# Convolution weights from one product with an identity pair, and new orders of each engine's work, in a fused convolution, state-space and expert kernel

**Profiler page.** How to read it: one execution, slowest core, us unless ns; L and a number is a source line. 1 busy time by engine, 2 the same in 40 slices (tenths; PEclk the granted TensorE clock), 3 DMA queues, 4 the chain that set the end, 5 groups by cost and what they waited for, 6 DMA issues and landing times.

```text
span 777.4 us, 13476 instructions
## 1 busy us (share of the span) xinstructions
PE 702.1 (90%) x4017; PEld 412.5 (53%) x4017; DVE 579.6 (75%) x1134; ACT 479.5 (62%) x778; POOL 214.2 (28%) x167
## 2 busy tenths in 40 slices
PE   2685889999999999999999999999999999988866
PEld 1554455655655555655555555555555556454432
DVE  3234558889697887879797887878797887898644
ACT  2053547676667576667667666767667676776544
POOL 3113233324242331214242332313242322403100
PEclk9786989999999999999999999999999999999978
DMA  5000003325160705234160706143160706051633
GB/s 112 21 14 27 0 26 92 124 70 184 35 217 25 225 1 170 81 108 143 41 210 25 226 0 195 56 119 132 46 205 25 226 6 228 5 205 47 214 127 112
DMA packets 59520, 80.17 MB, mean 103 GB/s; under 512 B 5172, under 2 KB 59368, under 8 KB 59496
## 3 DMA queue, kind: packets, MB, share of 16 engines
q1 hardware_dynamic: 59496, 79.88, 32.0%
HBM read 67.80 MB, written 4.33 MB: 93 GB/s over the span
## 4 chain that ended last, share of the span: by engine, by line
PE 76%; issue 8%; DVE 7%; ACT 5%; POOL 3%; DMA 1%; ACTq 0%; SPq 0%; DVEq 0%; POOLq 0%
PE bank L1050 13%; PE bank L939 13%; PE bank L1042 12%; PE bank L974 6%; PE bank L988 6%; PE bank L982 6%; PE bank L951 5%; PE bank L1001 3%; ACT gl L548 2%; PE bank L1017 2%; POOL lnr L435 2%; PE bank L1031 2%; PE bank L960 2%; PE bank L1006 1%; DVE al L715 1%
## 5 line engine op out<-in xcount | busy, mean ns | idle before, releaser
L548 ACT ACTIVATE gl<-bank,vcol 128x472 f32<-128x472 f32 x256 | 154.9, 651 | 107.0 <-PE bank L1042 87.6
L824 DVE TENSOR_TENSOR gl<-gl,cwb 128x472 f32<-128x472 f32 x256 | 167.9, 684 | 18.6 <-DMA cwb<-cw_rows 12.6
L435 POOL TENSOR_TENSOR lnr<-lnve,nhalf 118x8 f32<-118x8 f32 x48 | 87.2, 1825 | 294.0 <-DVE lnve L699 244.4
L1050 PE MATMUL bank<-gl,w2s 128*64 128x472 f32 x512 | 126.2, 576 | 0.0
L445 POOL TENSOR_TENSOR u<-xc,u 128x472 f32<-128x472 f32 x64 | 74.3, 1189 | 185.7 <-ACT u L515 185.7
L1042 PE MATMUL bank<-ah,w1h 64*128 64x472 f32 x256 | 63.4, 491 | 21.9 <-ACT gl L548 18.9
L1042 PEld LDWEIGHTS bank<-ah,w1h 64*128 64x128 f32 x256 | 24.4, 187 | 84.4 <-ACT gl L548 63.8
L1050 PEld LDWEIGHTS bank<-gl,w2s 128*64 128x64 f32 x512 | 33.8, 136 | 58.6 <-issue 47.3
L515 ACT ACTIVATE u<-bank,bias_g 128x472 f32<-128x472 f32 x64 | 38.2, 651 | 34.4 <-PE bank L974 34.4
L744 DVE TENSOR_TENSOR dt<-bank,dt 128x472 f32<-128x472 f32 x64 | 40.0, 646 | 24.0 <-PE bank L994 21.9
L982 PE MATMUL bank<-xc,xpw 128*64 128x472 f32 x256 | 56.1, 560 | 0.9 <-ACT u L515 0.7
(11 more groups left out here) (137 smaller groups left out, 1312.5 us busy)
## 6 DMA issues: line engine op xcount, KB each, us to landing
cwb<-cw_rows SPq DMA_DIRECT2D x128, 472.0 KB, 7.7
xs<-in_x_dram SPq DMA_DIRECT2D x16, 250.0 KB
cfd<-cf SPq DMA_DIRECT2D x16, 236.0 KB, 2.2
h2d<-h SPq DMA_DIRECT2D x16, 236.0 KB, 2.3
out_dram<-acc SPq DMA_DIRECT2D x16, 234.0 KB
w1f<-in_L_ffn_W_dram SPq DMA_DIRECT2D x2, 256.0 KB
cw_rows<-cwT SPq DMA_DIRECT2D x16, 29.5 KB, 1.6
wr_s<-in_L_tok_w_real_dram SPq DMA_DIRECT2D x1, 256.0 KB, 4.2
```

Of the source, the lines that this page charges most:

```text
L435: pool.tensor_tensor(lnr[:, i, :], lnve[:, i, :], nhalf[:, :], ALU.pow).then_inc(ln_r[i], 1)
L548: act.activation(gl[e % NGL][:, half(h)], HID[h][:, 0:W], ACT.Gelu, bias=b1c[:, e:e + 1]).then_inc(gelu_done, 1)
L824: dve.tensor_tensor(gl[e % NGL][:, half(h)], gl[e % NGL][:, half(h)], cwb[:, e, h, :], ALU.mult)\
L1050: mm = pe.matmul(YB[rows(p), 0:W], w2s[:, e, :], gl[e % NGL][:, half(p)], start=False, stop=(e == E - 1))
```

**Timings so far.**

- time, median of 3 runs: 780.44 us (779.22 to 780.69)
- profiled execution: its own time, its span: 779.23 us, 777.4 us
- TensorE matmuls busy: 702.1 us, 90%
- TensorE weight loads busy: 412.5 us, 53%
- VectorE busy: 579.6 us, 75%
- ScalarE busy: 479.5 us, 62%
- GpSimd busy: 214.2 us, 28%
- chain that ended last, by engine: PE 76%, issue 8%, DVE 7%, ACT 5%, POOL 3%
- mean granted TensorE clock: 0.968

**Task.**

```python
w_eff = cos(phases)[None, None, :] * w_real - sin(phases)[None, None, :] * w_imag   # [64, 64, 16]
h = conv1d(x, w_eff)                                  # 64 sequences, 64 channels, 235 places
# two state-space blocks on layernorm(h), each token a sequence of length 1
for i in range(2):
    xs, gate = split(layernorm(h) @ in_w + in_b)
    xc = silu(xs * conv_w[-1] + conv_b)
    dt, Bm, Cm = split(xc @ xproj_w)
    dt = softplus(dt @ dtproj_w + dtproj_b)
    y  = (dt * sum(Bm * Cm) + D_param) * xc * silu(gate)
    h  = y @ out_w + out_b + h
# then 8 experts on layernorm(h), with the two largest softmax weights of a token
h = h + sum_e cw[e] * (gelu(layernorm(h) @ W1[e] + b1[e]) @ W2[e] + b2[e])
```

**Modification.** The real and the imaginary weights are loaded one above the other into 128 partitions, and the phases come in a load of their own from ScalarE's queue. One VectorE product with cosine (upper half) and sine (lower half), in two parts of 8 taps, gives `wk`; TensorE multiplies it by `fold`, an identity above a negative identity, where it transposed before. `run_steps` and the `step` functions are gone: every engine has an explicit list, in which the calls are in a new order; the loop covers six iterations and what comes ahead of it and behind it is written out. The preparation of the layer and expert weights is split into parts that stand singly in the lists. `cw_rows` has a place for each chunk, and `cw_in` waits for the product that last read its part of `cwb`. The first chunk's `conv` waits for each bank of taps, not for all three.

```diff
-        wr_s = sb("wr_s", [COUT, CIN * K])
-        wi_s = sb("wi_s", [COUT, CIN * K])
...
-        wk2 = sb("wk2", [COUT, K, CIN])
+        wri = sb("wri", [2 * COUT, CIN * K])
...
+        fold = sb("fold", [2 * COUT, COUT])
+        wk = sb("wk", [2 * COUT, K + 3, CIN])
...
-        cw_dram = nc.dram_tensor("cw_rows", [EP, W], F32)
+        cw_dram = nc.dram_tensor("cw_rows", [NCH, EP, W], F32)
...
-        def run_steps(eng, step, depth):
-            for t in range(depth + 1):
-                step(*(t - k if t >= k else None for k in range(depth + 1)))
-            with eng.Fori(1, NCH - depth) as i:
-                step(*(i + depth - k for k in range(depth + 1)))
-            for t in range(NCH, NCH + depth):
-                step(*(t - k if t - k < NCH else None for k in range(depth + 1)))
...
             def cw_in(e, c):
+                landed, free = held(16 * (c + 1)), held(2 * E * c - 2 * (E - 1 - e))
                 if e == 0:
-                    sp.wait_ge(cw_rows_in, 16 * (c + 1))
+                    sp.wait_ge(cw_rows_in, landed)
+                if not first(c):
+                    sp.wait_ge(prod_ready, free)
...
+            pool.memset(fold[:, :], 0.0).then_inc(s_fold, 1)
+            pool.affine_select(out=fold[:, :], in_=fold[:, :], compare_op=ALU.not_equal, fill=1.0,
+                               base=0, pattern=[[-1, COUT]], channel_multiplier=1).then_inc(s_fold, 1)
+            pool.affine_select(out=fold[:, :], in_=fold[:, :], compare_op=ALU.not_equal, fill=-1.0,
+                               base=-COUT, pattern=[[-1, COUT]], channel_multiplier=1).then_inc(s_fold, 1)
...
-            pool.wait_ge(conv_in, ALL_CONV)
-            pool.wait_ge(sin_ready, 1)
-            pool.tensor_tensor(wk2[:, :, :], wi_s[:, :].rearrange("o (i k) -> o k i", k=K), angle(1), ALU.mult)\
-                .then_inc(wk2_ready, 1)
...
+            act.dma_start(ph[:, :], phases.rearrange("(a k) -> a k", a=1).broadcast_to([2 * COUT, K]))\
+                .then_inc(phases_in, 16)
...
-            link(dve.tensor_tensor(wk[:, 1:K + 1, :], wr_s[:, :].rearrange("o (i k) -> o k i", k=K), angle(0), ALU.mult))
-            dve.wait_ge(wk2_ready, 1)
-            dve.tensor_tensor(wk[:, 1:K + 1, :], wk[:, 1:K + 1, :], wk2[:, :, :], ALU.subtract).then_inc(wk_ready, 1)
+            def tap_weights(h):
+                k = slice(h * K // 2, (h + 1) * K // 2)
+                dve.wait_ge(conv_in, ALL_CONV)
+                dve.wait_ge(sin_ready, 1)
+                dve.tensor_tensor(wk[:, 1 + k.start:1 + k.stop, :], wri[:, :].rearrange("o (i k) -> o k i", k=K)[:, k, :],
+                                  cs[:, k].rearrange("o (k a) -> o k a", a=1).broadcast_to([2 * COUT, K // 2, CIN]),
+                                  ALU.mult).then_inc(wk_ready, 1)
...
-            for b, taps, _ in tap_banks():
+            def tap_blocks(b):
...
+                pe.wait_ge(wk_ready, min(b, 1) + 1)
                 for j in range(taps.start, taps.stop):
                     for p in range(2):
-                        mm = pe.transpose(bank[1 + b][:, (j % 4) * 128 + p * COUT:(j % 4) * 128 + (p + 1) * COUT],
-                                          wk[:, 2 * j + 1 - p:2 * j + 3 - p, :].rearrange("o k i -> o (k i)"),
-                                          ident[0:COUT, 0:COUT])
+                        mm = pe.matmul(bank[1 + b][:, (j % 4) * 128 + p * COUT:(j % 4) * 128 + (p + 1) * COUT],
+                                       wk[:, 2 * j + 1 - p:2 * j + 3 - p, :].rearrange("o k i -> o (k i)"),
+                                       fold[:, :], start=True, stop=True)
...
-                if first(c):
-                    pe.wait_ge([cwh_ready, cwl_ready, cwl_ready][part], (JT + 3) // 4)
                 for j in range(JT):
+                    if first(c) and part < 2 and j % 4 == 0:
+                        pe.wait_ge([cwh_ready, cwl_ready][part], j // 4 + 1)
```

The start of TensorE's list, its loop and its end. The other engines' lists are written in the same way:

```diff
+            transpose_x(0)
+            tap_blocks(0)
+            tap_blocks(1)
+            tap_blocks(2)
+            conv(0, 0)
+            conv(1, 0)
+            conv(2, 0)
+            center(0, 0)
+            vector_columns()
+            input_bias()
+            time_weights()
+            turn(0, 0)
+            project_in(0, 0, 0)
+            transpose_x(1)
...
+            with pe.Fori(2, 8) as i:
+                spread_states(0, 0, i + 2)
+                spread_states(1, 0, i + 1)
+                spread_states(0, 1, i + 2)
+                spread_states(1, 1, i + 1)
+                hidden(1, i)
+                conv(2, i + 3)
+                expert_bias(i)
+                center(0, i + 3)
+                hidden(2, i)
+                project_out(0, i + 2)
+                hidden(3, i)
+                project_out(1, i + 1)
+                expert_out(0, i)
+                hidden(4, i)
+                center(1, i + 2)
+                center(2, i + 1)
+                hidden(5, i)
+                expert_out(1, i)
+                expert_out(2, i)
+                expert_out(3, i)
+                hidden(6, i)
+                turn(1, i + 2)
+                turn(0, i + 3)
+                turn(2, i + 1)
+                hidden(7, i)
+                expert_out(4, i)
+                expert_out(5, i)
+                expert_out(6, i)
+                project_in(0, 0, i + 3)
+                project_in(1, 0, i + 2)
+                transpose_x(i + 4)
+                gate(i + 1)
+                project_in(0, 1, i + 3)
+                project_in(1, 1, i + 2)
+                expert_out(7, i)
+                project_states(0, 0, i + 3)
+                project_states(1, 0, i + 2)
+                project_states(0, 1, i + 3)
+                project_states(1, 1, i + 2)
+                project_dt(1, 0, i + 2)
+                project_dt(0, 0, i + 3)
+                project_dt(1, 1, i + 2)
+                conv(0, i + 4)
+                project_dt(0, 1, i + 3)
+                expert_weights(i + 1)
+                conv(1, i + 4)
+                tokens(i)
+                hidden(0, i + 1)
...
+            hidden(6, 14)
+            expert_out(3, 14)
+            hidden(7, 14)
+            turn(2, 15)
+            gate(15)
+            expert_out(4, 14)
+            expert_out(5, 14)
+            expert_weights(15)
+            hidden(0, 15)
+            hidden(1, 15)
+            expert_out(6, 14)
+            expert_out(7, 14)
+            tokens(14)
+            hidden(2, 15)
+            expert_bias(15)
+            expert_out(0, 15)
+            hidden(3, 15)
+            expert_out(1, 15)
+            expert_out(2, 15)
+            hidden(4, 15)
+            expert_out(3, 15)
+            hidden(5, 15)
+            hidden(6, 15)
+            hidden(7, 15)
+            expert_out(4, 15)
+            expert_out(5, 15)
+            expert_out(6, 15)
+            expert_out(7, 15)
+            tokens(15)
```

The expert weights' halves on VectorE:

```diff
-                if i == 0 and first(c):
-                    scale_layer_weights()
-                if i == 1 and first(c):
-                    split_expert_weights()
...
+            turned_lo(0, 0)
+            head_lo(1)
+            expert_high()
...
+            turned_lo(1, 0)
+            expert_low()
```

More of the change, by code:

```diff
@@ new lines, in _ @@
+            load_taps()
+            load(0)
+            load_layers()
+            load_experts()
+            load(1)
+            keep_c(0)
+            load(2)
+            load(3)
+            keep_c(1)
+            keep_c(2)
+            cw_out(0)
+            cw_in(0, 0)
+            cw_in(1, 0)
+            keep_h2(0)
+            cw_in(2, 0)
+            cw_in(3, 0)
+            cw_in(4, 0)
+            cw_in(5, 0)
+            cw_in(6, 0)
+            cw_in(7, 0)
+            load(4)
@@ new lines, in _ @@
+            load(5)
+            keep_c(3)
+            cw_out(1)
+            cw_in(0, 1)
+            cw_in(1, 1)
+            cw_in(2, 1)
+            cw_in(3, 1)
+            cw_in(4, 1)
+            cw_in(5, 1)
+            keep_h2(1)
+            cw_in(6, 1)
+            store(0)
+            cw_in(7, 1)
+            load(6)
+            cw_out(2)
+            keep_h2(2)
+            cw_in(0, 2)
+            keep_c(4)
+            cw_in(1, 2)
+            cw_in(2, 2)
+            cw_in(3, 2)
@@ new lines, in _ @@
+            cw_in(4, 2)
+            cw_in(5, 2)
+            cw_in(6, 2)
+            cw_in(7, 2)
+            cw_out(3)
+            keep_c(5)
+            keep_h2(3)
+            store(1)
+            cw_in(0, 3)
+            with sp.Fori(2, 8) as i:
+                cw_in(1, i + 1)
+                cw_in(2, i + 1)
+                cw_in(3, i + 1)
+                cw_in(4, i + 1)
+                cw_in(5, i + 1)
+                cw_in(6, i + 1)
+                store(i)
+                load(i + 5)
+                cw_in(7, i + 1)
+                cw_out(i + 2)
+                keep_h2(i + 2)
+                cw_in(0, i + 2)
+                keep_c(i + 4)
@@ new lines, in _ @@
```

(243 more changed lines are left out.)

1791 lines of the change are left out of this document (1553 added, 238 removed).

**After the run.** Change in run time: +0.41%.

The changed kernel takes 781.14 us (median of 20 runs, 779.48 to 787.43), the kernel before beside it 779.03 us (20 runs, 777.38 to 780.69). The ratio is 1.0041, 95% interval 1.0028 to 1.0054: slower by 0.4%, where 760 us were forecast. It compares the means, 782.28 and 779.06 us; the medians lie 0.3% apart, since the times of the changed kernel have a long upper end. Fourteen of the 20 runs took 779.5 to 782.9 us at a mean granted TensorE clock of 0.958 to 0.963, the other six 784.3 to 787.4 us at 0.948 to 0.956. The profiled execution took 780.65 us, its span is 778.8 us.

The account below looks back on a forecast made before the run. The prediction took TensorE to bound the kernel and summed 12 us from the ramp, 5 us from the loop and 3 us from the tail to 20 us, 780.4 to 760 us, with a range of 747 to 772 us.

Parts of the forecast that it names:

- 12 us from the start: Ramp: taps begin 6 us earlier, folding moved 3.6 us, expert-weight split with finer tap waits 2.5 us; 12 us allowed.
- 5 from the loop: Loop: the new order of the work wins 5 of the 13 us that TensorE waits in the steady middle.
- TensorE bounds the kernel: Whole kernel: TensorE is the limit, waiting little in the steady middle, from 166 to 626 us.
- the waits of the middle: 166 to 626 us: waits for GELU results, 9.5 us, and a turned tile's low half, 3.4 us; no order wins more.
- The product of the taps: Start: separate phase load, half product on VectorE, subtraction on TensorE with 18 products staying 18; taps near 8 us, 6 us won.
- The folding of the layer weights behind the centring: Ramp: folding, from 27.07 us to the centring at 30.71 us, moves into the layer norm power's shadow; 3.6 us won.
- the split of the expert weights off the chain: Ramp: the split leaves the second layer's norm, its second half holding the chain 1.24 us; 2.5 us with finer tap waits.
- 3 us from the tail: Tail: 6 us of TensorE idle, clock 0.69 between 740 and 760 us; 3 us won, with gate chain and GELU alternation remaining.
- The way to the other side: Loop iterations and written-out steps: one new 2.5 us wait in each of 14 costs 35 us, giving 800 us; slower: 0.09.

**Why the forecast of 20 us failed.**

The forecast was 760 us: 12 us from the start, 5 from the loop, 3 from the end. The kernel takes 781.14 us against 779.03 us. The main cause is that the two parts meant to win each win next to nothing. The new formation of the weights alone, with the old order of the work, takes 778.19 us beside 778.20 us, because its products on TensorE cost 5.6 us more than the transposes they replace and so take back nearly all of what it wins ahead of TensorE (6.5 us). And with the clock of the drain held by extra matmuls, so that its fall is out of the comparison, formation and new order together take 775.01 us (0.9952 of the kernel before on the same chip) and the formation with the old order 773.66 us (0.9935): the new order wins nothing either (whether it costs something their overlapping intervals leave open).

- **TensorE bounds the kernel, and the waits of the middle bound what an order can win there.** Right. Two sums of the expert stage lie 42.6 us apart in the new loop and 43.5 us before; over the seven intervals from the first to the eighth sum that is 299.8 us against 303.3 us, 3.5 us of the 5 us forecast. The loop covers six chunks only. In the four behind it, whose calls are written out, the intervals are 43.4 us on average, as before. From the eighth sum to the end, the changed kernel is 3.6 us slower (315.8 against 312.2 us).

- **The product of the taps: "whose 18 small products stay 18".** This is the term that was mis-sized, and it undoes the step: the sum took the work on TensorE as unchanged. The count of calls stayed, the time didn't: 36 records and 7.8 us, where 18 transposes were busy 2.2 us, 0.43 against 0.12 us for each, 3.6 times as much. The trace of the kernel before had the sign of it, four calls of a float32 product, the centring, that stand as eight records. About half of the 5.6 us is the pace: TensorE's first work, up to 21 to 24 us, runs at half clock in both kernels (a matmul of the convolution every 0.39 us, later every 0.22 us). The rest of the step held: with the old order the weights' load, the sine and the half product (1.0 us) let TensorE start at 7.52 us, where it started at 13.99 us. So 6.5 us were won ahead of TensorE and 5.8 us spent on it, and the first convolution began at 17.64 us against 18.54 us. In the new order the input is turned first, and it lands at 9.0 us only. With transposes in place of the products (the sine half left out) the first sum came 4.4 us earlier, and with the drain's clock held the whole kernel took 772.09 instead of 775.01 us. The Trainium skill, "TensorE: Matmul & The Clock Gate", section "Terms", says that on trn2 the transpose mode is 4 times faster for FP32. The trace is near it here, at 3.6 times, with 64 moving columns. With 125 to 128 moving columns it has 2.0 times: 0.107 us for a transpose of the input and 0.218 us for a product of the centring, at a clock of 1.0.

- **The folding of the layer weights behind the centring (3.6 us), and the split of the expert weights off the chain (with the finer waits 2.5 us).** The folding won 2.9 us: the centring starts at 26.00 us instead of 30.71 us, and 1.8 us of that lead are the convolution's. The first turns lead by 5.3 us (33.23 against 38.55 us) and the second pair, behind the place where the split stood, by 5.4 us (64.13 against 69.58 us). So no more than 0.1 us of lead is won where the split stood, not 2.5. But 5.4 us ahead there had become 1.3 us behind at the first sum. The forecast took the work of the ramp at one speed. The new lists do fill TensorE's gaps up to 113 us (17.4 us idle instead of 25.9 us), but the three stretches in which the granted clock is 0.5 (1.2 GHz) hold 32.8 us of busy time instead of 21.5 us, and the third of them is 13.7 us long where it was 6.9 us. The 11.3 us more at half clock cost 5.7 us. Against the old order with the same formation the new one does worse than break even: with the drain's clock held in both, the first sum came at 157.8 us in the old order and at 162.7 us in the new one, 4.9 us later. The loop wins most of it back (eighth sum at 461.0 and 461.8 us). This isn't the accident of one profile: five profiled runs with the new start have their first sum at 161.6 to 163.8 us, two with the new formation and the old order at 157.8 and 158.2 us, and two of the kernel before at 159.4 and 161.9 us. That the clock is the reason is argued from the busy times; no run held it in the ramp.

- **3 us from the tail.** Wrong in sign. The prediction had the row with a clock of 0.69 before it, and took it as a property of the stage and not as a cost that moves with the idle time. The tail idles as long as before (17.0 us in gaps over 0.25 us from 640 us on, before 17.1 us) and is as exposed to the clock. What shows this best is what the extra matmuls gave back: 781.14 us fell to 775.01 us, the kernel before from 779.08 to 775.12 us. As ratios to the kernel before, 1.0041 became 0.9952 and 1 became 0.9956. So the 0.4% by which the changed kernel is slower goes with the clock of its last 80 us; with that held, the two kernels are equal within 0.2%. Its single times say the same, 779.5 to 782.9 us at a mean clock of 0.958 to 0.963 and 784.3 to 787.4 us at 0.948 to 0.956. In the order alone there is a small loss too: with the clock held, the new lists take 306.5 us from the eighth sum to the last, the old ones 304.3 us.

- **The way to the other side, a new wait of 2.5 us in each step and 800 us.** It didn't happen. The kernel is slower without any such wait. The waits of the new loop are small (2.7 us for GELU and one of 1.8 us, over 214 us).

The stage where a lead was lost was always the same. Transposes in place of the products led by 6.3 us at the second to last sum and by 1.7 us at the last; the loop written out led by 4.5 us and then by nothing. In both the clock was at half for 17 us in between, with TensorE busy 14 of the 17 us, where the changed kernel had two stretches of 6.9 and 6.8 us. The Trainium skill, on the same page in the section "What's actually happening", calls the throttled state the default, from which activity releases. The runs agree: TensorE's first work runs at the slow pace, and with the gaps of the drain filled by matmuls that compute nothing of use, the clock stayed at 1.0 from 740 to 760 us, and the time fell by 6 us. How much of a lead is lost differs from run to run: with the loop written out the single times go from 777.0 us at a mean clock of 0.960 to 785.6 us at 0.946.

Open: which of the two orders is the better one behind the loop, since the run that joined the new loop to the old end lost 6.5 us in gaps of its own at the seam; why the ramp of the new order is the slower one, beyond the clock; and some 7 of the 19.3 us by which TensorE's busy time grew, which neither the products nor the half clock account for.

**What to carry to other kernels.**

A transpose and the product put in its place are not the same work on TensorE in float32 (0.12 and 0.43 us for each here). Before one is put for the other, count records and weight loads, not calls, and look for a call of the same kind in the trace at hand. In a ramp or a drain ask of each microsecond won at which clock it will be spent: leads of 4 to 6 us shrank to 0 and 1.7 us around one stretch of 17 us at half clock, and filling the gaps of the drain with matmuls that nobody reads was worth more (6 us) than the reordering of all five lists. And judge an early gain by a late event, such as the same chunk's last sum, before it is added up.

**What the hardware showed beyond that.**

TensorE starts slow, and the profile doesn't show it in the clock: up to 21.2 us (23.8 us in the kernel before) the column says 1.0, while the matmuls of the first convolution start 0.39 us apart, the pace of the stretches at 0.5, and then 0.22 us apart. A float32 product costs two records of 0.109 us at a clock of 1.0 and of 0.213 us at 0.5 (128 moving columns, the centring), and with 64 moving columns it is no cheaper (0.213 us at the slow pace). A float32 transpose is one record, of 0.208 us with 125 moving columns and 0.107 us with 64, at the slow pace.

The same instructions are faster written out than in the loop: 41.8 us for a chunk against 42.6 us, 0.8 us for each iteration, with the transfers of instructions growing from 12 before to 22 in the changed kernel and 32 with all written out. Extra work made both kernels faster: 53 matmuls in the drain took 6.1 us off one, 51 took 4.0 us off the other.
